# Centring the gate and up weights of experts 3 to 7 with two single-pass products instead of one fp32 product

## What was changed

For experts 3 to 7, DVE copies the raw weights into fp32r, which rounds them (`ew_hi`); GpSimd subtracts that from the raw weights and writes the rest as fp32r (`ew_lo`). PE multiplies both by an fp32r copy of `cmat`, one product after the other into the same PSUM bank. Experts 0 to 2 are centred as before. The two new steps are put between existing work of DVE and GpSimd, in the places that the diff shows.

```diff
+        ew_hi, ew_lo = (sb(s, [P, E - SPLIT_FROM, 2 * H], F32R) for s in ("ew_hi", "ew_lo"))
+        cmat_r = sb("cmat_r", [P, P], F32R)
...
@@ PE
             def centre(e):
                 pe.wait_ge(ew_loaded[e], 16)
+                nc.tensor.matmul(ps_c[e], cmat[:], ew[:, e], start=True, stop=True).then_inc(centred, 1)
+
+            def centre_split(e):
+                i = e - SPLIT_FROM
+                if i == 0:
+                    pe.wait_ge(cmat_r_ready, 1)
                 if e > 3:
                     pe.wait_ge(w_lo_ready, e - 3)
-                nc.tensor.matmul(ps_c[e], cmat[:], ew[:, e], start=True, stop=True).then_inc(centred, 1)
+                pe.wait_ge(ew_hi_ready, i + 1)
+                nc.tensor.matmul(ps_c[e], cmat_r[:], ew_hi[:, i], start=True, stop=False)
+                pe.wait_ge(ew_lo_ready, i + 1)
+                nc.tensor.matmul(ps_c[e], cmat_r[:], ew_lo[:, i], start=False, stop=True).then_inc(centred, 1)
...
                 if n == 0:
-                    centre(3)
+                    centre_split(3)
                     pe.wait_ge(ck_loaded[1], 16)
...
                 if n == 0:
                     for e in range(4, E):
-                        centre(e)
+                        centre_split(e)
...
@@ DVE
+            def gate_up_head(e):
+                dve.wait_ge(ew_loaded[e], 16)
+                nc.vector.tensor_copy(ew_hi[:, e - SPLIT_FROM], ew[:, e]).then_inc(ew_hi_ready, 1)
...
+            nc.vector.tensor_copy(cmat_r[:], cmat[:]).then_inc(cmat_r_ready, 1)
             stats_x(0)
...
             pad_odd_of_first()
+            gate_up_head(3)
             weight_tails(0)
             weight_tails(1)
             stats_x(2)
+            gate_up_head(4)
             weight_tails(2)
+            gate_up_head(5)
             stats_x(3)
             variance_x(2)
...
                 residual(n, 0)
                 if n == 0:
+                    gate_up_head(6)
+                    gate_up_head(7)
                     shift_x(2)
                     for e in range(3, E):
                         weight_tails(e)
...
@@ GpSimd
+            def gate_up_tail(e):
+                i = e - SPLIT_FROM
+                pool.wait_ge(ew_hi_ready, i + 1)
+                nc.gpsimd.tensor_tensor(ew_lo[:, i], ew[:, e], ew_hi[:, i].bitcast(F32), ALU.subtract
+                                        ).then_inc(ew_lo_ready, 1)
...
+            gate_up_tail(3)
+            gate_up_tail(4)
             rstd_x(2)
+            gate_up_tail(5)
+            gate_up_tail(6)
+            gate_up_tail(7)
             nc.gpsimd.iota(zr[:, :, TOKEN].bitcast(I32), pattern=[[P, CHUNKS * TT]], base=0, channel_multiplier=1
                            ).then_inc(ids_ready, 1)
```

More of the change, by code:

```diff
@@ L64 @@
 RING = 8
+SPLIT_FROM = 3
 NOWHERE = 1 << 20
@@ L183, in metaformer_moe @@
         centred, w_hi_ready, w_lo_ready = sem("centred"), sem("w_hi_ready"), sem("w_lo_ready")
+        cmat_r_ready, ew_hi_ready, ew_lo_ready = sem("cmat_r_ready"), sem("ew_hi_ready"), sem("ew_lo_ready")
         bn1_ready, ve1_ready, rstd1_made, rstd1_ready = (
```

## The program it belongs to

```python
x = x + relu(grouped_conv3x3(ln(x)) + bias)        # 4096 tokens of 128 channels
t = ln(x)                                          # per token
logits = t @ router_w.T; top 2 of E = 8 experts, softmax weights
g = einsum('sd,edh->esh', t, w_gate)               # d = 128, h = 256
u = einsum('sd,edh->esh', t, w_up)
y = einsum('esh,ehd->esd', silu(g) * u, w_down)
out = x + weighted sum of y over the two experts
```

## The kernel as it stood

| what | value |
|---|---|
| time, median of 3 runs | 207.12 us (206.91 to 207.46) |
| span of the profiled execution, first to last instruction | 204.1 us |
| PE busy | 186.5 us (91%) |
| DVE busy | 120.7 us (59%) |
| ACT busy | 112.5 us (55%) |
| GpSimd (POOL) busy | 125.7 us (62%) |
| share of PE in the chain that ended last | 83% |
| mean granted TensorE clock | 0.977 of full speed |
| PE idle before the centring products | 1.9 us, of the whole span |

### One profiled run, no edit

How to read it: one execution, slowest core, us unless ns; L and a number is a source line. 1 busy time by engine, 2 the same in 40 slices (tenths; PEclk the granted TensorE clock), 3 DMA queues, 4 the chain that set the end, 5 groups by cost and what they waited for, 6 DMA issues and landing times.

```text
span 204.1 us, 4522 instructions
## 1 busy us (share of the span) xinstructions
PE 186.5 (91%) x1184; PEld 162.1 (79%) x1184; DVE 120.7 (59%) x484; ACT 112.5 (55%) x251; POOL 125.7 (62%) x143
## 2 busy tenths in 40 slices
PE   6899999999999999999999999999999999998300
PEld 6666889989988867888899898899989998997200
DVE  5273977567567868875565565656566655654200
ACT  2397568447643136647666665766666666664100
POOL 6504047786677677777677567644577777765710
PEclk9999999999999999999999999999999999999955
DMA  5999900111110155436554865652135455511100
GB/s 171 349 392 388 330 8 15 40 44 40 34 49 31 40 138 130 139 109 160 155 165 127 281 166 169 183 159 89 56 107 152 134 160 150 158 42 36 51 15 0
DMA packets 22407, 26.34 MB, mean 129 GB/s; under 512 B 4192, under 2 KB 16996, under 8 KB 22384
## 3 DMA queue, kind: packets, MB, share of 16 engines
q1 hardware_dynamic: 18032, 17.46, 29.0%
q0 software_dynamic: 4064, 8.60, 12.3%
q10 hardware_dynamic: 288, 0.01, 0.1%
HBM read 15.84 MB, written 11.41 MB: 133 GB/s over the span
## 4 chain that ended last, share of the span: by engine, by line
PE 83%; DVE 4%; POOL 2%; DMA 2%; issue 2%; ACT 1%; POOLq 1%; SPq 1%
PE ps_gu L347 20%; PE ps_y L451 15%; PE ps_gu L433 9%; PE ps_gu L423 9%; PE ps_gu L428 8%; PE ps_h L441 8%; PE ps_z L412 4%; POOL out L1047 2%; DMA xt<-x_rows 2%; PE ps_gu L364 2%; PE ps_h L377 2%; PE ps_y L377 2%; PE ps_y L334 1%; PE ps_z L334 1%; PE ps_y L326 1%
## 5 line engine op out<-in xcount | busy, mean ns | idle before, releaser
L1034 POOL DMA_INDIRECT zsb<-zt x38 | 37.0, 973 | 18.9 <-issue 9.1
L1047 POOL DMA_INDIRECT out<-zt x38 | 36.9, 971 | 15.2 <-issue 9.8
L598 ACT ACTIVATE sg<-ps_gu,zt 128x256 f32<-128x256 f32 x76 | 36.0, 474 | 15.8 <-PE ps_gu L433 12.0
L347 PE MATMUL ps_gu<-pad,ckw 128*128 128x256 f32 x192 | 44.1, 382 | 0.1
L451 PEld LDWEIGHTS ps_y<-wall,hT 128*128 128x128 f32 x304 | 39.5, 191 | 4.7 <-issue 2.0
L895 DVE TENSOR_TENSOR hh<-ps_gu,sg 128x512 f32<-128x512 f32 x38 | 26.3, 691 | 28.3 <-ACT sg L598 28.2
L451 PE MATMUL ps_y<-wall,hT 128*128 x304 | 40.3, 276 | 1.5 <-ACT hT L605 1.5
L1025 POOL DMA_INDIRECT zsa<-zr x32 | 31.8, 993 | 14.7 <-DVE zr L784 8.0
L347 PEld LDWEIGHTS ps_gu<-pad,ckw 128*128 128x128 f32 x192 | 35.5, 189 | 6.6 <-issue 1.8
L423 PE MATMUL ps_gu<-wall,z_hi 128*128 x76 | 33.6, 442 | 0.2 <-ACT z_hi L592 0.2
L903 DVE SCALAR_TENSOR_TENSOR zt<-ps_y,zt 128x128 f32<-128x128 f32 x76 | 23.1, 346 | 16.2 <-PE ps_y L451 16.2
(11 more groups left out here) (150 smaller groups left out, 215.7 us busy)
## 6 DMA issues: line engine op xcount, KB each, us to landing
zt<-zsb SPq DMA_DIRECT2D x38, 131.0 KB, 2.2
zt<-zsa SPq DMA_DIRECT2D x38, 67.0 KB, 2.3
xt<-x_rows SPq DMA_DIRECT2D x8, 256.0 KB, 7.1
ew<-gate_up_w SPq DMA_DIRECT2D x8, 256.0 KB, 6.6
xp<-x_pairs SPq DMA_DIRECT2D x8, 256.0 KB, 7.9
zsb<-nulls SPq DMA_DIRECT2D x8, 131.0 KB, 7.3
wall<-down_w SPq DMA_DIRECT2D x1, 1024.0 KB, 11.6
ckw<-conv_k SPq DMA_DIRECT2D x2, 384.0 KB, 6.0
```

The costliest lines, as they stand in the source:

```text
L347: last = nc.tensor.matmul(dst, ckw[:, h * BANDS + k, :], pad[n % 2][:, h * IMG:(h + 1) * IMG, below:below + PAIRS, dx:dx + WW], start=k == ...
L598: nc.scalar.activation(sg[u % 2][:, s, :], ps_gu[u % 2][:, s * N:s * N + H], ACT.Silu, scale=zt[:, u % RING, s, RSTD:RSTD + 1]).then_inc(s ...
L1034: nc.gpsimd.indirect_dma_start(zsb, bass.IndirectOffsetOnAxis(row[:, SLOT_B:SLOT_B + 1].bitcast(U32), 0), row, None, bounds_check=last_row ...
L1047: nc.gpsimd.indirect_dma_start(out, bass.IndirectOffsetOnAxis(row[:, TOKEN:TOKEN + 1].bitcast(U32), 0), row[:, ACC:ACC + P], None, bounds_ ...
```

## A guess before measuring

PE was taken to bound the kernel; nearly all of its 2.0 us saving turns into waiting for GpSimd, so the kernel ends 0.1 us later. Forecast 207.2 us, range 206.4 to 208.2 us.

## Measured

Run time went up by 0.93%.

| what | before | after |
|---|---|---|
| time, median | 207.03 us (206.91 to 207.46, 4 runs) | 208.43 us (208.21 to 210.21, 4 runs) |
| ratio to before | | 1.0093, 95% interval 1.005 to 1.0136 |
| span of the profiled execution | 204.1 us | 206.7 us (its own time 208.39 us) |
| PE busy | 186.5 us | 185.9 us |
| DVE busy | 120.7 us | 124.3 us |

The kernel is 1.4 us slower, and the interval of the ratio lies above 1. PE has less to do, DVE and GpSimd have more. The two profiled spans differ by 2.6 us, more than the medians, so I read the cause from the first 30 us and not from the ends. The 1.9 us that the table before calls idle time of PE before the centring products belong to the weight loads (PEld, eight times 0.24 us); PE itself had no idle time from 14 to 28 us.

The account below looks back on a forecast made before the run.

Parts of the forecast that it names:

- the time of the last tail: GpSimd's last subtraction, expert 7: ready at 21.35 us, from a start at 17.9 us and three subtractions of 1.15 us.
- DVE being held by the subtractions: DVE beside GpSimd's subtractions: the prediction had no term for it.
- PE's saving: PE's centring products: 0.86 us becomes 0.46 us, saving 0.40 us per expert, 2.0 us for five.
- That PE would wait for GpSimd and lose the saving: PE before the next convolution: nearly all 2.0 us becomes waiting; PE goes on at about 21.7 us, against 21.57 us.
- DVE's delay by the head copies: DVE's statistics before GpSimd's rstd step: new head copies delay them 0.4 us, bounded by 0.68 us.
- later now: DVE's residual, 23.01 to 23.48 us before: would come later and hold the next transposes, leaving a gain of 0.7 us.
- My case for a faster kernel: GpSimd subtraction of only 0.7 us: PE done at about 20.3 us, 206.4 us; faster by over 0.3% had chance 0.2.
- My case for a slower one: Subtractions of 1.5 us, head copies of 0.68 us: PE 1.3 us later, 208.4 us; slower by over 0.3%, chance 0.24.

## Looking back

### Why the prediction was wrong

**The outcome and its main cause.** The kernel went from 207.03 to 208.43 us (ratio 1.0093, 1.005 to 1.0136); I forecast 207.2 us, within 206.4 to 208.2 us. The main cause is GpSimd's subtractions, which make the input of each second product (the tail). The last three are late for PE, and while one runs it holds DVE. The last tail is ready at about 21.98 us, so PE starts its next convolution, the first of chunk 1, at 22.53 us instead of 21.57 us; and DVE's residual of chunk 0 begins at 24.91 us instead of 23.01 us. The two delays meet at nearly the same point, PE's row transposes of chunk 0, which stand behind the convolution and need the residual. They come about 1.0 us late, and everything behind them to about 70 us is PE work in series. Two steps of the forecast failed: the time of the last tail, put at 21.35 us, and DVE being held by the subtractions, which stood in the sum with nothing.

**Which runs show it.** Each of the two chains is late enough by itself, so that removing one gives nothing back. When PE no longer waited for the last three tails, the kernel stayed at 209.21 us (ratio 1.0086): PE stood idle for 1.50 us until the residual was written. With the old fp32 products and only the added work of DVE and GpSimd it was 209.22 us (ratio 1.0081). With the same added copies on DVE but no subtractions it was 207.16 us (ratio 1.0015, 0.9987 to 1.0042). The traces say the same. Counted from PE's transposes of x at about 14.1 us, ahead of all delays, the row transposes came after 10.34 us before the change, 11.37 us after it, 11.39 us without PE's waits, 11.35 us with the added work alone, and 10.36 us with the copies but no subtractions. When the subtractions were held back until DVE's short shift step (see below) was done, DVE was on time but PE was not: the convolution started at 22.85 us, and the kernel took 210.22 us (ratio 1.015). In that profile the granted clock also fell to 0.50 and made the convolution 1.5 us longer, so the run does not price PE's wait alone.

**PE's saving: right.** I counted 0.86 us for one fp32 product and 0.46 us for two single-pass products. With experts 3 and 4 alone split, the trace has both side by side: 0.86 us for an fp32 product (two records) and 0.23 us for each single-pass product, and the row transposes came 0.79 us earlier than before the change. That kernel took 206.43 us (ratio 0.9974, 0.9947 to 1.0), so the saving reached the row transposes where no product waited for its tail; at the end its gain is not clear of noise.

**That PE would wait for GpSimd and lose the saving: right in kind, too small.** I put the start of the three subtractions at 17.9 us, their length at 1.15 us and PE's next convolution at 21.7 us. They started at 18.25 us and took 1.24 us each, the product behind the last took 0.50 us and not 0.35 us, and PE went on at 22.53 us. This is the first step that failed, the time of the last tail: 21.35 us forecast, 21.98 us measured. A gain of 2.0 us became 2.96 us of waiting (22.53 us, less the 19.57 us that the old 21.57 us would be without the 2.0 us).

**DVE's delay by the head copies: right for the copies, without the interference.** The head copies are DVE's new copies, which round the weights. They stand ahead of the statistics that GpSimd's rstd step (one over the standard deviation) needs, and the three subtractions stand behind that step. I allowed 0.4 us, at most 0.68 us. The rstd step began at 16.65 us instead of 15.79 us, 0.86 us late. With the copies and no subtractions it was only 0.35 us late. A head copy alone takes 0.42 us; the one of expert 5 took 0.95 us because a subtraction was running. With that copy moved behind the statistics, the rstd step was on time (1.71 us behind the transposes of x, against 1.70 us before the change and 2.58 us after it), and the kernel took 208.15 us (ratio 1.004).

**That DVE would be held: put at nothing.** This is the second step that failed. I used the residual only as a cap on a gain, "later now", and did not work out its slack. The shift, a DVE operation of 0.17 us in front of the normalisation, took 1.21 us beside a subtraction; 0.86 + 1.04 us make the 1.9 us by which the residual was late. Before the change it ended at 23.48 us and PE needed it at 24.60 us, a slack of 1.1 us. My case for a faster kernel needed a subtraction of 0.7 us, and it took 1.24 us; with that length, the kernel was slower than before even without PE's waits. My case for a slower one came to 208.4 us, the measured time, but from subtractions of 1.5 us and head copies of 0.68 us: that agreement is luck.

**What the Trainium skill says of this.** The Trainium skill, page "SBUF — State Buffer", section "Who interferes with whom", states that a copy or cast in a mode that uses two ports, and a DVE operation with two SBUF inputs, share ports with a GpSimd instruction that reads SBUF, and that the one that comes second waits for the whole of the first. The traces agree for both: a cast of 0.42 us took 0.95 us and a shift with two SBUF inputs took 1.21 us, and neither ended before the subtraction had. No run shows which mode the cast was in. They agree on the exception as well: the subtraction of weights from PSUM, one SBUF input, took 0.69 us at 14.13 us while GpSimd subtracted. One measurement differs: two casts ran from 17.06 to 17.81 us inside GpSimd's rstd step (16.65 to 18.29 us), which reads SBUF too, and were not held. Here the measurement decides: not every GpSimd instruction that reads SBUF holds a cast.

**What stays open.** By the start of the second stage's first down product the two traces differ by 1.36 us (80.30 and 81.66 us), of which 1.07 us are the chains above. The other 0.3 us are not from these chains: from the logits of chunk 0 to that product it was 55.27 us in the kernel before, 55.56 us after the change, and 55.49 to 55.55 us in all six other kernels, also in those that lost nothing. Behind that product, single profiles of several of these kernels show PE waiting for loads of rows, up to 2.0 us, and I have not tried what makes them late. So the 1.0 us by which the added work alone delayed the row transposes does not account for the whole 1.7 us that it cost.

### What to carry to other kernels

Moving work to an engine that the page shows idle has two prices beside its duration: the moment at which its input and its queue let it start, and what it does to other engines while it runs. Take each engine's list around the change, add both, and follow every chain to the first place where it meets the bottleneck engine. Here a slack of 1.1 us was overrun by two held operations, a copy of 0.42 us and a step of 0.17 us. And work out how many of the pieces are ready in time: with two of five experts split the row transposes came 0.79 us earlier, with all five 1.03 us later.

### What the runs showed of the hardware

A GpSimd subtraction of 128 x 512 fp32 in SBUF took 1.24 to 1.29 us, and a DVE cast of the same size 0.41 to 0.43 us. A small DVE operation that met a running subtraction waited to its end: 0.17 us became 1.21 to 1.24 us in the four kernels that had the two together, and it was 0.17 us in the kernel without subtractions and in the one that held them back. Two DVE casts that ran during GpSimd's rstd step took 0.75 us together and were not held.

With three waits of PE in a row, the granted clock fell to 0.50 in one profile, and a convolution half took 4.10 us instead of 2.59 us. PE had been busy 0.55 us of 2.0 us and 1.21 us of 2.2 us before it fell; the changed kernel has nearly the same waits (0.86 and 1.19 us busy), and its profile shows 1.00 throughout that stretch. The Trainium skill, page "TensorE: Matmul & The Clock Gate", section "What's actually happening", says that the default state is the throttled one and that activity lifts it. The one trace in which the clock fell agrees: with PE busy without a gap it went from 0.50 at 22.8 to 25.2 us back to 1.00 from 26.2 us.
